# Cross-attention of a three-block layer: units of two heads and one batch row instead of one head and two batch rows

**Trace summary.** One profiled execution on the slowest core, in us unless ns is written; L12 is line 12 of the kernel. 1 busy time (PEld: TensorE's weight loads), 2 busy tenths in 40 slices (PEclk: granted clock), 3 DMA queues, 4 the chain that ended last, 5 costly groups with the idle time before them and its releaser, 6 DMA issues.

```text
span 620.5 us, 9298 instructions
## 1 busy us (share of the span) xinstructions
PE 609.2 (98%) x3182; PEld 497.2 (80%) x3182; DVE 513.7 (83%) x732; ACT 418.7 (67%) x549; POOL 11.6 (2%) x24
## 2 busy tenths in 40 slices
PE   8999999999999999999999999999999999999997
PEld 7888998998985788888888888586766788888886
DVE  5776766566798999999999997898757999999996
ACT  4655544555465988888888886466465887887874
POOL 1000000000400000000000000000000000000000
PEclk9999999999999999999999999999999999999999
DMA  8562222201843899999999999776735799999990
GB/s 325 217 284 85 85 85 85 78 7 44 359 163 157 303 363 349 347 363 351 364 342 351 369 351 346 268 271 217 259 135 191 286 364 349 378 352 361 371 353 24
DMA packets 26661, 160.53 MB, mean 259 GB/s; under 512 B 3344, under 2 KB 3472, under 8 KB 10768
## 3 DMA queue, kind: packets, MB, share of 16 engines
q1 hardware_dynamic: 26496, 159.99, 68.9%
q10 hardware_dynamic: 144, 0.26, 0.1%
HBM read 159.97 MB, written 0.26 MB: 258 GB/s over the span
## 4 chain that ended last, share of the span: by engine, by line
PE 88%; DVE 6%; DMA 2%; ACT 2%; issue 2%; DVEq 0%; ACTq 0%
PE PS L454 23%; PE PS L456 22%; PE PS L455 22%; PE PS L933 4%; PE PS L832 2%; PE PS L542 2%; DVE ring_low L1467 2%; PE PS L870 2%; DMA spare<-in_mask 1%; PE PS L1008 1%; PE PS L705 1%; PE PS L906 1%; PE PS L567 1%; PE PS L559 1%; PE PS L773 1%
## 5 line engine op out<-in xcount | busy, mean ns | idle before, releaser
L1467 DVE TENSOR_TENSOR ring_low<-ring,high 128x2048 fp32r<-128x2048 f32 (+1 forms) x139 | 280.6, 2019 | 3.6 <-ACT high L1064 3.4
L1064 ACT CAST high<-ring 128x2048 fp32r<-128x2048 f32 (+1 forms) x137 | 232.7, 1702 | 7.3 <-PE PS L825 3.7
L454 PE MATMUL PS<-high,nTl 128*128 128x512 f32 x296 | 122.1, 412 | 0.6 <-DVE ring_low L1467 0.6
L456 PE MATMUL PS<-ring_low,nTh 128*128 128x512 f32 x296 | 116.1, 392 | 0.0
L455 PE MATMUL PS<-high,nTh 128*128 128x512 f32 x296 | 115.7, 391 | 0.0
L454 PE MATMUL PS<-high,hTl 128*128 128x512 f32 x182 | 71.1, 390 | 0.0
L456 PE MATMUL PS<-ring_low,hTh 128*128 128x512 f32 x182 | 71.0, 390 | 0.0
L455 PE MATMUL PS<-high,hTh 128*128 128x512 f32 x182 | 70.8, 389 | 0.0
L456 PEld LDWEIGHTS PS<-ring_low,nTh 128*128 128x128 f32 x296 | 55.5, 188 | 12.4
L454 PEld LDWEIGHTS PS<-high,nTl 128*128 128x128 f32 x296 | 55.7, 188 | 10.5 <-issue 0.5
L455 PEld LDWEIGHTS PS<-high,nTh 128*128 128x128 f32 x296 | 55.9, 189 | 9.7
(11 more groups left out here) (293 smaller groups left out, 999.1 us busy)
## 6 DMA issues: line engine op xcount, KB each, us to landing
ring<-in_w SPq DMA_DIRECT2D x64, 1024.0 KB, 4.8
ring<-in_gu SPq DMA_DIRECT2D x33, 1024.0 KB, 6.9
ring<-in_dn SPq DMA_DIRECT2D x33, 512.0 KB, 6.8
ring<-in_wq SPq DMA_DIRECT2D x8, 1024.0 KB, 4.9
ring<-in_wo SPq DMA_DIRECT2D x8, 1024.0 KB, 4.8
qk_sb<-in_qk SPq DMA_DIRECT2D x8, 640.0 KB, 4.0
vo_sb<-in_vo SPq DMA_DIRECT2D x8, 640.0 KB, 3.9
ring<-in_in_w SPq DMA_DIRECT2D x4, 1024.0 KB, 8.8
```

The costliest lines, as they stand in the source:

```text
L454: mm(dst, sl, mh, start=start, stop=False, **kw)
L456: return mm(dst, sh, ml, start=False, stop=stop, **kw)
L1064: nc.scalar.copy(high[:, c % HIGHS, 0:n], ring[:, c % SLOTS, 0:n]).then_inc(hi_ready, 1)
L1467: return V.tensor_tensor(dst, src, hi.bitcast(F32), ALU.subtract)
```

**Timings so far.**

- median of 3 runs: 622.07 us (621.88 to 622.99)
- the profiled execution's own time: 622.23 us
- its span in the profile: 620.5 us
- busy: PE (TensorE matmul): 609.2 us (98%)
- busy: DVE (VectorE): 513.7 us (83%)
- busy: ACT (ScalarE): 418.7 us (67%)
- TensorE clock granted: 1.00 throughout
- cross-attention, last matmul into the sum: ends at 160.6 us
- first experts, about 190 to 385 us: PE busy 194.0 of 195 us
- second experts, 466 us to the end: PE busy 150.2 of 154.5 us

**Task.**

```python
def xattn(text_hidden, vision_tokens, vision_mask, Wq, Wk, Wv, Wo):   # x is (2, 64, 512), ctx is (2, 1024, 256)
    q = (text_hidden @ Wq).reshape(B, 64, 16, 128).transpose(0, 2, 1, 3)
    k = (vision_tokens @ Wk).reshape(B, 1024, 8, 128).transpose(0, 2, 1, 3)
    v = (vision_tokens @ Wv).reshape(B, 1024, 8, 128).transpose(0, 2, 1, 3)
    k, v = jnp.repeat(k, 2, axis=1), jnp.repeat(v, 2, axis=1)
    scores = jnp.einsum('bhtd,bhsd->bhts', q, k) / sqrt(128)
    attn = nan_to_num(softmax(where(vision_mask[:, None, None, :], scores, -inf), axis=-1), nan=0.0)
    out = jnp.einsum('bhts,bhsd->bhtd', attn, v).transpose(0, 2, 1, 3).reshape(B, 64, 2048)
    return out @ Wo

x = x + xattn(layernorm(x), ctx_1024, mask, Wq, Wk, Wv, Wo)
x = x + mamba_and_experts(layernorm(x), ...)     # 8 experts of 2048, every one computed for all tokens
x = x + attention_and_experts(layernorm(x), ...) # 32 gated experts of 256 and a shared one
```

**Modification.** A unit is now two heads (g) and one batch row (b), eight units in all. ScalarE multiplies the probabilities by the reciprocal of their sum (zero for a row without context) before they are transposed (`x_scale`). In `x_mix` a 128x128 tile of the context stands still and the transposed probabilities of both heads move, 256 columns; the mixed rows come out with features on partitions, so `x_co` of VectorE and `x_coT` of TensorE are gone, and one pair of copies for each unit remains. The mixing runs one unit late: that of unit u-1 lies between the scores of unit u. The float32 mixing of the first head is gone, the second context block is loaded after the second query weights, and the start and the end have orders of their own; the loops over heads are written out. The last pair of heads has its values and outputs together at the end, in the order: both values, then both outputs. In both expert stages the transpose of step s-1 goes ahead of the down projection of step s-2, and the copies behind it ahead of the splits of weights. Empty lines are left out of the diff.

```diff
...
 XKV, XD = 8, 128
+PAIR = 2
+PAIRS = XKV // PAIR
+UNITS_X = PAIRS * B
...
-            pT0 = ring[:, 4, 0:SC * P].rearrange("p (c q) -> p c q", c=SC)
+            pTh = ring_low[:, 4, :].rearrange("p (c g q) -> p c g q", c=SC, g=PAIR)
+            pTl = ring_low[:, 5, :].rearrange("p (c g q) -> p c g q", c=SC, g=PAIR)
+            coTh = high[:, 3, CHUNK // 2:CHUNK].rearrange("p (k g b q) -> p k g b q", k=KC, g=PAIR, b=B)
             cxh = ring_low[:, 6:8, :].rearrange("p b (c n) -> p b c n", b=B, c=SC)
             pr = sb("pr", [P, B, S2], scope=scope)
...
-            co = sb("co", [P, B, DC], scope=scope)
-            coTh, coTl = sb("coTh", [P, KC, B, P], F32R, scope), sb("coTl", [P, KC, B, P], F32R, scope)
+            qph, qpl = sb("qph", [P, PAIR, KC, B, P], F32R, scope), sb("qpl", [P, PAIR, KC, B, P], F32R, scope)
+            coTl = sb("coTl", [P, KC, PAIR, B, P], F32R, scope)
             oTh, oTl = sb("oTh", [P, 2, T], F32R, scope), sb("oTl", [P, 2, T], F32R, scope)
...
+        def x_qp(j):
+            return PS[:, 2 if j == 2 else 4, :]
+        def x_tr(u, g):
+            banks = (1, 2) if u >= UNITS_X - 2 and g == 0 else (6, 5)
+            return [PS[:, n, :] for n in banks]
+        def x_co(u, kc=None):
+            if kc is None:
+                return PS[:, 5, :]
+            if u == UNITS_X - 1:
+                return PS[:, 5 + kc, 0:256]
+            return PS[:, 5, kc * 256:(kc + 1) * 256]
...
                 load(cT[:, 0, :, n * 512:(n + 1) * 512], ctxT[:, 0, :, n * 512:(n + 1) * 512], L["cT0" if n == 0 else "cT0b"])
-            load(cT[:, 1], ctxT[:, 1], L["cT1"])
             load(cx[:, 0], ctx[:, 0], L["cx0"])
             sp.wait_ge(qp_ready, 1)
             load(qk_sb[:], qk[1], L["qk"])
+            load(cT[:, 1], ctxT[:, 1], L["cT1"])
+            sp.wait_ge(qp_ready, 2)
...
+            def x_probT(u, g):
+                pe.wait_ge(pn_ready, u * PAIR + g + 1)
+                if u < UNITS_X - 2:
+                    if g:
+                        pe.wait_ge(pT_copied, u * 4 + 2)
+                    elif u:
+                        pe.wait_ge(coT_copied, u)
+                elif g:
+                    pe.wait_ge(coT_copied, u)
+                else:
...
+            def x_mix(u, kc):
+                b = u % B
+                if kc == 0:
+                    if u < B:
+                        pe.wait_ge(LO["cx"], 2 * b + 2)
+                    pe.wait_ge(pT_copied, u * 4 + 4)
+                w = slice(kc * P, (kc + 1) * P)
+                for s in range(SC):
+                    i = mm3(x_co(u, kc).rearrange("p (g q) -> p g q", g=PAIR), (cxh[:, b, s, w], cxl[:, b, s, w]),
+                            (pTh[:, s], pTl[:, s]), start=(s == 0), stop=(s == SC - 1))
+                if kc or u == UNITS_X - 1:
                     i.then_inc(co_ready, 1)
...
+            def x_unit(u):
+                p, b = u // B, u % B
+                nxt = p < PAIRS - 1
+                if not nxt and b:
+                    pe.wait_ge(pT_copied, u * 4 - 2)
+                x_score(u, 0)
+                if b == 0:
+                    x_qproj(PAIR * p + 1)
+                elif nxt:
+                    x_qproj(PAIR * p + 2)
+                x_mix(u - 1, 0)
+                if b and nxt:
+                    pe.wait_ge(qp_copied, PAIR * p + 3)
+                x_score(u, 1)
+                if b:
+                    x_value(PAIR * p - 1)
+                x_mix(u - 1, 1)
                 if nxt:
...
+                    pe.wait_ge(s_max, u * PAIR + 1)
+                    x_q(PAIR * p + 2 + b, x_scores[0][:, 0:256])
+                    if b == 0:
+                        x_value(PAIR * p - 2)
+                    x_probT(u, 0)
+                    x_out(PAIR * p - 2 + b)
+                    x_qT(PAIR * p + 2 + b)
+                    x_probT(u, 1)
+                else:
+                    x_probT(u, 0)
+                    if b == 0:
+                        x_value(PAIR * p - 2)
+                    x_probT(u, 1)
+                    x_out(PAIR * p - 2 + b)
...
+            x_qproj_full(1)
+            x_probT(0, 0)
             x_score(0, 1)
-            x_probT(0, 0)
-            x_q_full(1)
-            pe.wait_ge(L["cx0"], 16)
-            x_mix_full(0, 0)
+            pe.wait_ge(s_max, 1)
+            x_score_parts(0, 1)
+            x_q(2, x_ma)
             x_probT(0, 1)
-            x_mix_full(0, 1)
-            x_qproj_full(1)
-            pe.wait_ge(LO["cx"], 2)
-            x_mix(0, 1, 0)
...
-            with pe.Fori(1, XKV - 1) as j:
-                x_head(j, True)
-            x_head(XKV - 1, False)
...
+            x_qT(2)
+            pe.wait_ge(s_max, 2)
+            x_score(1, 1)
+            pe.wait_ge(s_max, 3)
+            x_qproj(2)
+            x_mix(0, 0)
+            x_mix(0, 1)
+            x_q(3, x_scores[0][:, 0:256])
+            x_probT(1, 0)
+            x_qT(3)
+            x_probT(1, 1)
+            for u in range(2, UNITS_X):
+                x_unit(u)
+            x_mix(UNITS_X - 1, 0)
+            x_mix(UNITS_X - 1, 1)
             pe.wait_ge(LO["vo"], XKV)
...
-                mm(dst, v[kc][0], c[kc][0], start=False, stop=False)
-            pe.wait_ge(coT_copied, 2 * XKV)
-            for kc in range(KC):
-                i = mm(dst, v[kc][0], c[kc][1], start=False, stop=(kc == KC - 1))
-            i.then_inc(oT_ready, 1)
-            keep_warm(3, PS[:, 5, :])
+            pe.wait_ge(coT_copied, UNITS_X)
+            last = [(qkh, qkl), (voh, vol)]
+            dst = [PS[:, 1 + g, 0:256].rearrange("p (h b q) -> p h b q", h=2, b=B) for g in range(PAIR)]
+            hl = [[[rows_of_head(a[:, kc, g]) for a in (coTh, coTl)] for kc in range(KC)] for g in range(PAIR)]
+            for g, (vh, vl) in enumerate(last):
+                mm3(dst[g], (vh[:, 0:P], vl[:, 0:P]), hl[g][0], start=True, stop=False)
+            pe.wait_ge(H["coT"], UNITS_X + 1)
+            for g, (vh, vl) in enumerate(last):
+                mm(dst[g], vl[:, P:2 * P], hl[g][1][0], start=False, stop=False)
+                mm(dst[g], vh[:, P:2 * P], hl[g][1][0], start=False, stop=False)
+            pe.wait_ge(coT_copied, UNITS_X + 1)
+            for g, (vh, vl) in enumerate(last):
+                mm(dst[g], vh[:, P:2 * P], hl[g][1][1], start=False, stop=True).then_inc(oT_ready, 1)
...
@@ -836,10 +882,10 @@
                 cu, cd = up_chunk(C_W1, t), down_chunk(C_W1, t - 2, STEPS1)
                 up(t % 2, cu, i, first=(t == 0))
+                if t >= 1:
+                    turn(s - 1, (t + 1) % 2)
                 if t >= 2:
                     down(s - 2, t % 2, cd, i)
-                if t >= 1:
-                    turn(s - 1, (t + 1) % 2)
...
+            def x_scale(u, g):
+                act.wait_ge(x_dve, u * 4 + 2 * g + 2)
+                nc.scalar.mul(pr[:, g, :], pr[:, g, :], xval[:, g:g + 1]).then_inc(pn_ready, 1)
...
-            def q_full_copy(j):
-                act.wait_ge(q0_ready, j + 1)
-                nc.scalar.copy(q_sb[:], x_ma).then_inc(q0_copied, 1)
             cT_high(0, 0)
             cT_high(0, 1)
-            q_full_copy(0)
-            x_copies(0, 2)
+            x_qp_high(0)
+            nT_high(1, 0, 4, nT)
+            x_exp(0, 0)
+            x_qp_high(1)
+            x_scale(0, 0)
+            x_pT_high(0, 0)
             cT_high(1, 0)
             cT_high(1, 1)
-            nT_high(1, 0, 4, nT)
-            x_exp(0, 0)
-            for n in range(2):
-                act.wait_ge(pT_ready, n + 1)
-                nc.scalar.copy(pT0[:, n * 4:(n + 1) * 4, :].rearrange("p c q -> p (c q)"), x_tr[n]).then_inc(pT_copied, 1)
+            qk_high(2)
...
+            def x_unit(u):
+                p, b = u // B, u % B
+                nxt = p < PAIRS - 1
+                vo_high(PAIR * p - 2 + b)
+                if b == 0:
+                    x_qp_high(PAIR * p + 1)
+                elif nxt:
+                    x_qp_high(PAIR * p + 2)
+                x_softmax(u, 0)
+                if nxt:
+                    qk_high(PAIR * p + 2 + b)
+                if b:
+                    x_oT_high(PAIR * p - 1, oT_flat, x_ma)
+                    if not nxt:
+                        vo_high(XKV - 2)
+                x_exp(u, 1)
+                x_coT_high(u - 1)
+                x_scale(u, 1)
+                if nxt:
+                    x_q_copy(PAIR * p + 2 + b)
+                if b == 0:
+                    x_oT_high(PAIR * p - 2, oT_flat, x_ma)
+                if u == UNITS_X - 1:
+                    in_high(0)
+                x_pT_high(u, 0)
+                if nxt:
+                    x_qT_high(PAIR * p + 2 + b)
+                x_pT_high(u, 1)
...
+            def x_recip(u, g):
+                dve.wait_ge(exp_done, u * PAIR + g + 1)
+                V.reciprocal(xrec[:, g:g + 1], xsum[:, g:g + 1]).then_inc(x_dve, 1)
+                dve.wait_ge(x_dve, u * 4 + 2 * g + 1)
```

(197 more changed lines are left out.)

290 lines of the change are left out of this document (107 added, 183 removed).

**After the run.** Change in run time: +3.3%.

The changed kernel takes 642.59 us, median of 4 runs (641.78 to 643.62), against 622.12 us before (4 runs, 621.88 to 622.99): a ratio of 1.0326 (1.031 to 1.0342). It is 20.5 us slower. Its profiled execution has a span of 640.3 us, with a mean granted TensorE clock of 0.992.

The account below looks back on a forecast made before the run. The prediction took TensorE, never idle in cross-attention, as the bound: 622.1 us, less 4.1 us of removed work, plus 2.5 us of waiting at the ends, gives 620.5 us, range 616.8 to 625.3 us.

Parts of the forecast that it names:

- As long as the new order keeps the others out of its way: Cross-attention, heads 2 to 6: TensorE busy for all 96.31 us, so time is its instructions' sum if other engines don't delay it.
- What goes: Cross-attention: 16 transpose pairs of mixed rows save 3.5 us, replacing float32 mixing by split passes 0.6 us; together 4.1 us less.
- What comes: Cross-attention: ScalarE's scaling, 18.4 us, fits its idle half; TensorE waits 1.5 us at the first unit, 1 us at the last.
- The expert stages keep their time: Expert stages: same TensorE work, and it hardly waits there already, so the reordering is worth nothing.
- The strongest way to the other side: Cross-attention: TensorE waits 0.5 us in each of six middle units, twice that at both ends; about 625.5 us; slower got 0.32.

**Why the prediction was wrong.**

The prediction was 620.5 us, within 616.8 to 625.3; measured were 642.59 us against 622.12 us.

The main cause of the loss is the order of two loads. The new list of loads puts the next head's query weights behind the value weights, whose load waits for a split on VectorE. The query weights have one buffer, which is free at about 74.5 us in the unit looked at; their load goes out at 77.62 us, shares the transfer with the other, and lands at 82.6 us, and TensorE sits idle for 2.56 us until they are split. With only these two loads exchanged the kernel took 629.75 us, 12.8 us of the 20.5 us less, and TensorE's wait for the weights fell from 12.1 to 1.6 us. With the late order put into the kernel before, and nothing else, that one went from 622.0 to 657.6 us. Of the 12.8 us, TensorE's idle time is 9.7 us (29.4 to 19.7 us in the profiled executions: 10.5 us of waits less, and short ones in their place). The other 3.1 us are its busy time, 610.9 to 607.8 us for the same 3142 matmuls; that fits the clock, which was granted at 0.96 over units 3 to 6 and at 1.00 with the loads exchanged.

The rest of the 20.5 us: with the scaling of the probabilities left out as well, the kernel took another 5.3 us less (624.5 us), and 2.5 us remained against the kernel before. The shares hold for this order of removal; with the loads still late, leaving out the scaling brought 1.5 us in one run.

Point by point:

- "As long as the new order keeps the others out of its way" was the condition under which TensorE's instructions add up to the time. This is the step that failed. The prediction then looked for waits in the chain of exponential, scaling, transpose and split alone. It had no term for the weights' loads, though the diff moves them; they cost 12.8 us. The trace before gave the measure:

```profile
46.01 0.35 SPq L314 DMA_DIRECT2D qk_sb<-in_qk  x1
...
50.00 1.27 ACT L1094 CAST qkh<-qk_sb 128x1280 fp32r<-128x1280 f32 x1 [0.66 <-DMA qk_sb<-in_qk]
51.30 1.49 DVE L1467 TENSOR_TENSOR qkl<-qk_sb,qkh 128x1280 fp32r<-128x1280 f32 x1 [1.38 <-ACT qkh L1094]
...
55.40 0.28 PE L454 MATMUL PS<-qkh,nTl 128*128 128x256 f32 x1
```

  A query weights' load took 4.0 us to land and the two splits 1.27 and 1.49 us; they were done at 52.8 us, and the first use was at 55.4 us. A slack of 2.6 us can't bear 3 us of waiting and 1 us of a shared transfer.
- What goes: the transposes of mixed rows did go, at 0.22 us a pair, and the float32 mixing too. In the middle units the gain was eaten even with the loads exchanged: a unit took 17.9 to 18.2 us, a head had taken 17.9 to 18.1 us. In one unit looked at, the two groups of transposes of probabilities begin 0.21 and 0.28 us later than usual, each about 0.15 us behind a split of VectorE (of the mixed rows, of the first head's probabilities); in the next, two gaps of 0.3 us lie at other places. That is 0.5 to 0.6 us a unit, more than the 0.44 us that its two pairs of transposes had cost. The same gaps stand with the scaling left out, so they are not the scaling's. The prediction's sum had no such term; only its less likely case of 625.5 us did.
- What comes: 2.5 us were allowed for the scaling, at the first and last unit. With the loads exchanged, leaving the scaling out made the kernel 5.3 us faster (629.75 to 624.5 us). The place was right, and so were the waits for the scaled tile themselves, 1.7 us at the first unit and 1.1 us at the last; the price of the scaling was twice that. A wait at the last unit for the split of the probabilities (1.4 us, then 0.7 us) goes with it, and the clock has a share: over the first 50 us it was granted at 0.97 with the scaling and 1.00 without, and TensorE's busy time fell by 1.7 us, from 607.8 to 606.1 us.
- The expert stages keep their time: right. From the end of cross-attention to the end of the kernel it was 459.9 us before and 459.4 us after.
- The strongest way to the other side, as the prediction called it, short waits in each middle unit and double waits at the ends, gave 625.5 us. It did not name the loads, and so its time was too low by 17 us. Its 0.5 us in each middle unit, in the chain of transposes and splits, is about what stays when the loads are exchanged, but the scaling has no part in it.

What stays open: with the loads exchanged and the scaling left out, the kernel was still 2.5 us above the one before, though 4.1 us of TensorE's work had been reckoned away. Its busy time was in fact 3.1 us lower (606.1 against 609.2 us), but its idle time 5.5 us higher (16.8 against 11.3 us), 3.8 us of it in the first 50 us. The waits of the new start (2.0 us for query weights, 1.4 us for the split of probabilities) and the short ones in the middle are there to see, but no run took them away one by one. How much of the 12.8 us is the late issue and how much the shared transfer was not parted either; for one load the timeline has 3 us for the first and 1 us for the second.

**What to carry to other kernels.**

When a diff regroups compute, go through the list of loads as its own program: for each buffer that is refilled, compare the time from its last read to its next use with issue, transfer and split, and look at what stands ahead of the load in its queue. A load whose buffer is free must not stand behind a wait for something that comes later. The Trainium skill (Trainium Kernel Development and Optimization, Best Practices) advises to double-buffer so that transfer and compute overlap; here, with one buffer split in place, the overlap lived on 2.6 us of slack, and the exchanged order used it up. And a recurring idle stretch of TensorE costs more than itself: in the kernel before with late weights, 4.8 us of waiting cost a head 7 us, because the matmuls behind each wait ran at the lower clock.

**What the runs showed of the hardware.**

The clock fell after waits of only a few microseconds. With 2.56 us idle, matmuls started at the usual distance of 0.12 us for 1.5 us more, and then ran at 1.2 GHz for about 3 us (granted clock 0.50 from 87.81 to 90.80 us; eight transposes in 1.56 us instead of 0.80 us). With 4.75 us idle, they were slow from the start, for 4 us. TensorE at that moment, and the stretch from the end of the wait, in the kernel before with the value weights loaded first:

```profile
60.73 0.41 PE L454 MATMUL PS<-qkh,nTl 128*128 128x256 f32 x1
60.94 0.41 PE L455 MATMUL PS<-qkh,nTh 128*128 128x256 f32 x1
```

```profile
59.28:63.29 4.01, 4.01 (x19) 4.01 (x19) 1.80 (x6) 2.34 (x5) 0.00 (x0) 0.50 0.00 0
```

The matmuls follow each other at 0.21 us instead of 0.12 us. Not every wait did this: the unit before the first of these, with a wait of 2.97 us (until 64.96 us in the changed kernel), went on at full pace, at a granted clock of 1.00 up to the next wait. Why the longer wait was spared is not shown.
